# Eight instead of four tiles transposed by TensorE, the bias in 256-column pieces, two more factor sums on GpSimd

**Profiler page.** One profiled execution on the slowest core, in us unless ns is written; L12 is line 12 of the kernel. 1 busy time (PEld: TensorE's weight loads), 2 busy tenths in 40 slices (PEclk: granted clock), 3 DMA queues, 4 the chain that ended last, 5 costly groups with the idle time before them and its releaser, 6 DMA issues.

```text
span 211.6 us, 2238 instructions; the slowest of 8 cores (210.0 to 211.6 us)
## 1 busy us (share of the span) xinstructions
PE 112.8 (53%) x682; PEld 81.7 (39%) x682; DVE 161.1 (76%) x223; ACT 150.9 (71%) x238; POOL 125.5 (59%) x87
## 2 busy tenths in 40 slices
PE   5500033553610000000005999889999989899994
PEld 2100022532500000000004777445445778688883
DVE  0356679999999989989967999486999999551111
ACT  2399999999999808997958888398979792500000
POOL 1233485976965004999699819999997978000000
PEclk9999999999999999999999999999999999999999
DMA  4999999999999999999999999699991197711111
GB/s 128 248 331 308 347 317 336 333 352 334 327 347 339 339 327 356 325 350 341 259 307 336 341 342 311 237 240 328 322 350 71 23 193 139 197 50 51 53 50 50
DMA packets 17840, 54.68 MB, mean 258 GB/s; under 512 B 9378, under 2 KB 11426, under 8 KB 11812
## 3 DMA queue, kind: packets, MB, share of 16 engines
q1 hardware_dynamic: 17828, 54.54, 80.6%
HBM read 50.34 MB, written 2.10 MB: 248 GB/s over the span
## 4 chain that ended last, share of the span: by engine, by line
PE 33%; DMA 22%; DVE 22%; ACT 11%; issue 10%; SPq 1%; POOL 1%; ACTq 0%; DVEq 0%
PE ps_f L1009 15%; DMA f_hi<-fac 10%; DMA ctxo<-c_own 9%; DVE cmx L711 8%; PE ps_att L938 8%; PE ps_f L944 8%; ACT f_hi L552 4%; DMA xo<-x_own 3%; DVE sqm L716 3%; ACT ps_att L563 3%; PE ps_t L899 2%; ACT ps_f L563 1%; DVE dscr L835 1%; ACT xqT L658 1%; DVE xnT L739 1%
## 5 line engine op out<-in xcount | busy, mean ns | idle before, releaser
L1009 PE MATMUL ps_f<-f_hi,xnT 128*128 128x256 f16 x256 | 42.7, 273 | 1.6 <-issue 1.5
L899 PE MATMUL ps_t<-ident,nbuf 128*128 128x128 f32 x96 | 19.8, 375 | 35.9 <-POOL nbuf L467 24.2
L1009 PE MATMUL ps_f<-f_lo,xnT 128*128 128x256 f16 x128 | 34.9, 273 | 0.0
L899 PEld LDWEIGHTS ps_t<-ident,nbuf 128*128 128x128 f32 x96 | 16.1, 196 | 41.6 <-POOL nbuf L467 31.8
L716 DVE TENSOR_REDUCE sqm<-ps_att 128x1 f32<-128x1024 f32 x22 | 26.3, 1218 | 5.3 <-ACT ps_att L563 5.3
L938 PE MATMUL ps_att<-wq,xqT 128*128 128x512 bf16 x128 | 29.5, 379 | 1.3 <-DVE xo L808 1.3
L924 PE MATMUL ps_t<-ident,sc 128*128 128x128 f32 x4 | 1.5, 373 | 51.7 <-DVE sc L744 33.3
L1009 PEld LDWEIGHTS ps_f<-f_hi,xnT 128*128 128x128 f16 x256 | 25.0, 98 | 5.4 <-issue 2.3
L881 DVE SCALAR_TENSOR_TENSOR xo<-ps_f,sc,xo 128x256 f32<-128x256 f32 x16 | 7.7, 481 | 17.5 <-PE ps_f L1009 17.5
L924 PEld LDWEIGHTS ps_t<-ident,sc 128*128 128x128 f32 x4 | 0.6, 159 | 52.7 <-issue 51.5
L483 POOL TENSOR_TENSOR xo<-xo,dscr 128x1024 f32<-128x1024 f32 x8 | 18.9, 2363 | 0.1
(11 more groups left out here) (137 smaller groups left out, 338.9 us busy)
## 6 DMA issues: line engine op xcount, KB each, us to landing
stage<-x_rest SPq DMA_DIRECT2D x8, 1024.0 KB, 17.9
stage<-c_rest SPq DMA_DIRECT2D x8, 1024.0 KB, 14.6
stage<-fac SPq DMA_DIRECT2D x8, 1024.0 KB, 19.2
ctxo<-fac SPq DMA_DIRECT2D x6, 1024.0 KB, 12.4
xo<-x_own SPq DMA_DIRECT2D x4, 1024.0 KB, 11.8
ctxo<-c_own SPq DMA_DIRECT2D x4, 1024.0 KB, 22.3
wq<-x_rest SPq DMA_DIRECT2D x4, 1024.0 KB, 24.0
wq<-c_rest SPq DMA_DIRECT2D x3, 1024.0 KB, 14.8
```

The costliest lines, as they stand in the source:

```text
L899: last = pe.transpose(dst[:, k * P:(k + 1) * P], src[:, k * P:(k + 1) * P], ident[:, :])
L1009: last = pe.matmul(dst, nT[:, t, s, k * P:(k + 1) * P], ff[:, cb, k, :], start=(k == 0 and i == 0), stop=(k == KT - 1 and i == len(parts) ...
```

**Starting point.**

| | before |
|---|---|
| median of the runs | 213.4 us |
| the profiled execution, its own time | 213.38 us |
| its span, slowest core (3) | 211.6 us |
| spans of the 8 cores | 210.0 to 211.6 us |
| busy: PE, DVE, ACT, POOL | 112.8, 161.1, 150.9, 125.5 us |
| PE busy from 164 to 190 us | 23.60 of 26 us |
| PE busy from 190 to 211.6 us | 18.86 of 21.6 us |
| DVE busy from 150 to 164, 164 to 190 us | 13.09 of 14, 21.55 of 26 us |
| POOL busy from 150 to 164, 164 to 190 us | 12.51 of 14, 13.43 of 26 us |
| four transposing DMAs, from issue to landing | 4.3 to 4.4 us each |
| granted TensorE clock, mean of each core | 0.998 to 1.000 |

**Reference program.**

```python
def fp8_quant_dequant(x):                    # one scale for the whole tensor
    scale = 448.0 / max(max(abs(x)), 1e-12)
    return clip(x * scale, -448, 448).astype(float8_e4m3fn).astype(float32) / scale
def xattn(input, weight, bias):              # bias: the mask, zeros here
    return einsum('bmk,bkn->bmn', fp8_quant_dequant(input), fp8_quant_dequant(weight)) + bias
def ffn(x, factors, bias):                   # factors (8, 1024, 1024)
    return einsum('btd,rde->bte', x, factors) / sqrt(8) + bias

x = x + xattn(layernorm(x), ctx_2048, mask)  # x, ctx (4, 1024, 1024)
x = x + ffn(layernorm(x), factors, bias)
```

**Modification.** Tiles 4 to 7 are normalised into nbuf and transposed by TensorE as tiles 0 to 3 are (TURNED is 8), each between two products of the second layer; the four DMA transposes are gone. The bias is added by GpSimd in pieces of 256 columns: for the first column half after the result of a tile, and the store waits for it; for the second half before the result, as before. Factor units 13 and 14 are summed by GpSimd instead of VectorE, and the middle step of unit 12 moves to GpSimd too. The lists of steps are new for every engine. The code of the DMA transposes stays in the file, unused.

```diff
-TURNED = 4
+TURNED = 8
...
+BIAS_SEQ = [[int(w[6]) for w in at(POOL_ORDER, ('bias',)) if w[5] == str(cb)] for cb in range(2)]
...
 # store, SyncE
-                sp.wait_ge(res_done, g + 1)
+                if cb == 0:
+                    sp.wait_ge(biased[0], BIAS_SEQ[0].index(t) + 1)
+                else:
+                    sp.wait_ge(res_done, g + 1)
...
-            def add_bias(t):
-
-                po.wait_ge(bias_kept, 1)
-                po.wait_ge(n_done, t + 1)
-                if t >= TURNED:
+            def add_bias(cb, t):
+
+                if cb == 0:
+                    po.wait_ge(res_done, FFN_SEQ.index((0, t)) + 1)
+                else:
+                    po.wait_ge(bias_kept, 1)
+                    po.wait_ge(n_done, t + 1)
                     po.wait_ge(hi_done, t + 1)
-                po.tensor_tensor(xo[:, t, 0:OWN], xo[:, t, 0:OWN], biasb[:, :], ALU.add).then_inc(biased, 1)
+                own = slice(cb * BW, (cb + 1) * BW)
+                po.tensor_tensor(xo[:, t, own], xo[:, t, own], biasb[:, own], ALU.add).then_inc(biased[cb], 1)
...
 # result, VectorE
-                dve.wait_ge(biased, t + 1)
+                if cb == 1:
+                    dve.wait_ge(biased[1], BIAS_SEQ[1].index(t) + 1)
```

The lists from the last part of the kernel on (the earlier parts are reordered slightly as well):

```diff
 # TensorE
-    chunkend.0 suma.1 chunktop.0 chunkend.1 chunktop.1 sumb.1 chunkend.2 suma.2 sumb.2 chunktop.2 suma.3
-    chunkend.3 chunkend.4 chunkend.5 chunktop.3 sumb.3 chunktop.4 chunktop.5 chunktop.6 chunkend.6 chunktop.7
-    chunkend.7 product.2 turn.0 product.3 turn.1 product.4 turn.2 product.5 fmax.0 product.6 turn.3 product.7
-    second.00 second.01 second.02 second.03 second.04 second.05 fmax.1 second.07 second.06 second.15 second.13
-    second.11 second.10 second.16 second.14 second.17 second.12
+    chunkend.0 suma.1 chunktop.0 chunkend.1 chunktop.1 sumb.1 chunktop.2 chunkend.2 suma.2 chunktop.3 chunkend.3
+    sumb.2 chunktop.4 chunkend.4 suma.3 chunktop.5 chunkend.5 sumb.3 chunktop.6 chunkend.6 chunktop.7 chunkend.7
+    product.2 turn.0 product.3 turn.1 product.4 turn.2 product.5 fmax.0 product.6 turn.3 product.7 second.00
+    turn.4 second.01 turn.5 second.02 turn.6 second.03 turn.7 second.04 fmax.1 second.05 second.07 second.06
+    second.15 second.13 second.11 second.10 second.16 second.14 second.17 second.12
 # GpSimd
-    mask.6 fours.4 twos.4 fours.5 twos.5 fours.6 twos.6 round.x7 fours.8 ones.4 ones.5 ones.6 bias.0 twos.8
-    fours.9 less.x7 bias.1 twos.9 fours.10 twos.10 bias.2 ones.10 ones.9 way.1 fours.11 mask.7 twos.11 ones.11
-    ones.8 fours.12 ones.12 bias.3 bias.4 bias.5 bias.6 bias.7 way.2 way.3
+    less.x0 round.x1 round.x2 less.x1 less.x2 round.x3 less.x3 mask.5 mask.6 round.x5 round.x6 mask.7 less.x5
+    less.x6 fours.4 twos.4 fours.5 ones.4 twos.5 fours.6 ones.5 twos.6 round.x7 fours.8 ones.6 fours.9 twos.8
+    twos.9 fours.10 twos.10 ones.10 ones.9 fours.11 twos.11 ones.11 less.x7 way.1 fours.12 fours.13 fours.14
+    twos.14 twos.13 ones.14 ones.13 ones.8 bias.15 bias.00 bias.13 twos.12 ones.12 bias.01 bias.11 bias.02
+    bias.10 bias.03 bias.16 bias.04 way.2 bias.14 way.3 bias.05 bias.17 bias.07 bias.12 bias.06
 # VectorE
-    lessend.c6 roundtop.c7 roundend.c7 lesstop.c7 lessend.c7 add.0 add.1 inverse.0 ranks.7 add.2 inverse.1 low.0
-    inverse.2 add.3 low.1 ftop.0 add.4 inverse.3 low.2 inverse.4 fscale.0 add.5 flow.00 flow.01 add.6 inverse.5
-    low.3 ranks.13 low.4 inverse.6 add.7 result.00 low.5 result.01 twos.12 inverse.7 low.6 result.02 ranks.14
-    low.7 result.03 ranks.15 result.04 ftop.1 result.05 fscale.1 flow.10 result.07 flow.11 result.06 result.15
-    result.13 result.11 result.10 result.16 result.14 result.17 result.12
+    lessend.c6 roundtop.c7 roundend.c7 lesstop.c7 lessend.c7 add.0 add.1 inverse.0 ranks.7 inverse.1 low.0 add.2
+    ftop.0 add.3 inverse.2 low.1 add.4 inverse.3 low.2 inverse.4 fscale.0 add.5 flow.00 flow.01 inverse.5 add.6
+    low.3 inverse.6 add.7 result.00 low.4 result.01 inverse.7 low.5 ranks.15 low.6 result.02 result.03 ftop.1
+    low.7 result.04 fscale.1 result.05 flow.10 flow.11 result.07 result.06 result.15 result.13 result.11
+    result.10 result.16 result.14 result.17 result.12
 # ScalarE
-    offsetend.c6 scale.c7 offsettop.c7 offsetend.c7 above.x7 floor.x7 square.0 bound.00 norm.0 square.1 high.0
-    norm.1 square.2 high.1 bound.01 norm.2 square.3 high.2 square.4 norm.3 fhigh.00 fhigh.01 square.5 high.3
-    high.4 square.6 norm.4 high.5 norm.5 high.6 square.7 norm.6 bound.10 high.7 norm.7 bound.11 fhigh.10
+    offsetend.c6 scale.c7 offsettop.c7 offsetend.c7 above.x7 floor.x7 bound.00 square.0 norm.0 square.1 high.0
+    norm.1 bound.01 square.2 high.1 norm.2 square.3 high.2 square.4 norm.3 fhigh.00 fhigh.01 square.5 high.3
+    norm.4 square.6 high.4 norm.5 square.7 high.5 norm.6 bound.10 high.6 norm.7 bound.11 high.7 fhigh.10
     fhigh.11
```

More of the change, by code:

```diff
@@ L73 @@
 SCALAR_ORDER = """
[L74 to L78, removed]
@@ L79 @@
-    above.x2 offsettop.x4 floor.x2 offsetend.x4 offset.x3 above.x3 scale.x5 offset.x5 scale.x6 offset.x6
-    floor.x3 above.x5 above.x6 floor.x5 scale.x7 floor.x6 offset.x7 offsetend.c0 scaleend.c0 offsettop.c0
-    scaletop.c0 scale.c1 offsetend.c1 offsettop.c1 scale.c2 offsetend.c2 offsettop.c2 scale.c3 offsettop.c3
+    sum.0 sum.1 dev.0 dev.1 sum.2 sum.3 dev.2 dev.3 sum.4 sum.5 dev.4 sum.6 sum.7 dev.5 dev.6 dev.7 sum.8 sd.0
+    sum.9 dev.8 dev.9 sum.10 sum.11 dev.10 sum.12 dev.11 sum.13 sum.14 dev.12 dev.13 dev.14 sum.15 sum.16 dev.15
@@ new lines @@
+    sum.17 dev.16 dev.17 sum.18 sum.19 dev.18 dev.19 sum.20 sum.21 dev.20 sum.22 sum.23 dev.21 dev.22 dev.23
+    sum.24 sum.25 dev.24 dev.25 sum.26 sum.27 sum.28 dev.26 dev.27 dev.28 sum.29 sum.30 dev.29 sum.31 dev.30
+    dev.31 sroot.0 scale.x0 scale.x4 scale.x1 offset.x0 offsettop.x4 offset.x1 scale.x2 offsetend.x4 above.x1
+    offset.x2 floor.x1 scale.x3 above.x2 offset.x3 floor.x2 scale.x5 offset.x5 above.x3 floor.x3 scale.x6
+    above.x5 offset.x6 floor.x5 above.x6 scale.x7 floor.x6 offset.x7 offsetend.c0 scaleend.c0 scaletop.c0
@@ L82 @@
+    offsettop.c0 scale.c1 offsetend.c1 offsettop.c1 scale.c2 offsetend.c2 offsettop.c2 scale.c3 offsettop.c3
     offsetend.c3 scale.c4 offsettop.c4 offsetend.c4 scale.c5 offsettop.c5 offsetend.c5 scale.c6 offsettop.c6
-    offsetend.c6 scale.c7 offsettop.c7 offsetend.c7 above.x7 floor.x7 square.0 bound.00 norm.0 square.1 high.0
-    norm.1 square.2 high.1 bound.01 norm.2 square.3 high.2 square.4 norm.3 fhigh.00 fhigh.01 square.5 high.3
-    high.4 square.6 norm.4 high.5 norm.5 high.6 square.7 norm.6 bound.10 high.7 norm.7 bound.11 fhigh.10
+    offsetend.c6 scale.c7 offsettop.c7 offsetend.c7 above.x7 floor.x7 bound.00 square.0 norm.0 square.1 high.0
@@ L88 @@
 VECTOR_ORDER = """
[L89 to L93, removed]
+    keep.0 peak.0 peak.1 keep.1 peak.2 peak.3 peak.4 peak.5 peak.6 peak.7 root.0 peak.8 peak.9 take.0 ctx.0
+    peak.10 peak.11 take.1 peak.12 peak.13 take.2 peak.14 take.3 peak.15 peak.16 peak.17 take.4 ctx.1 peak.18
+    take.5 peak.19 peak.20 peak.21 peak.22 peak.23 take.6 ctx.2 peak.24 peak.25 take.7 peak.26 peak.27 peak.28
+    ctx.3 peak.29 peak.30 peak.31 xtop.0 xmax.0 xscale.0 ctx.4 ctx.5 ctx.6 ctx.7 roundend.x4 roundtop.x4 ctx.8
+    ctx.9 lesstop.x4 ctx.10 ctx.11 ctx.12 ctx.13 lessend.x4 ctx.14 ctx.15 ctx.16 ctx.17 ctop.0 cscale.0 alpha.0
     roundend.c0 lessend.c0 roundtop.c0 lesstop.c0 roundend.c1 roundtop.c1 lessend.c1 lesstop.c1 roundend.c2
@@ L102 @@
+    result.10 result.16 result.14 result.17 result.12
 """
 POOL_ORDER = """
-    fold.1 fold.3 fold.5 fold.7 fold.9 fold.11 xn.0 fold.13 xn.1 xn.2 fold.15 mask.0 xn.3 fold.17 mask.1 xn.4
-    xn.5 fold.19 fold.21 fold.23 xn.6 mask.2 xn.7 fold.25 fold.27 mask.4 fold.29 fold.31 floor.x0 mask.3
-    round.x0 less.x0 round.x1 less.x1 round.x2 less.x2 round.x3 less.x3 round.x5 round.x6 mask.5 less.x5 less.x6
-    mask.6 fours.4 twos.4 fours.5 twos.5 fours.6 twos.6 round.x7 fours.8 ones.4 ones.5 ones.6 bias.0 twos.8
@@ L108 @@
-    fours.9 less.x7 bias.1 twos.9 fours.10 twos.10 bias.2 ones.10 ones.9 way.1 fours.11 mask.7 twos.11 ones.11
-    ones.8 fours.12 ones.12 bias.3 bias.4 bias.5 bias.6 bias.7 way.2 way.3
+    fold.1 fold.3 fold.5 fold.7 fold.9 fold.11 xn.0 fold.13 xn.1 xn.2 xn.3 fold.15 mask.0 xn.4 fold.17 fold.19
+    xn.5 fold.21 fold.23 fold.25 xn.6 xn.7 fold.27 mask.1 fold.29 fold.31 mask.2 mask.4 floor.x0 mask.3 round.x0
+    less.x0 round.x1 round.x2 less.x1 less.x2 round.x3 less.x3 mask.5 mask.6 round.x5 round.x6 mask.7 less.x5
@@ L126 @@
     load.0 load.1 load.2 load.3 load.4 load.5 load.6 load.7 load.8 load.9 load.10 load.11 load.12 load.13
-    load.14 load.15 flip.4 store.0 flip.5 flip.6 flip.7 store.1 store.2 store.3 store.4 store.5 store.6 store.7
-    store.8 store.9 store.10 store.11 store.12 store.13 store.14 store.15
+    load.14 load.15 store.0 store.1 store.2 store.3 store.4 store.5 store.6 store.7 store.8 store.9 store.10
+    store.11 store.12 store.13 store.14 store.15
 """
```

(9 more changed lines are left out.)

**Forecast.** The prediction took TensorE to bound the kernel from 163.6 us to the end. It summed 0.5 us for transposes and 0.2 us of waiting, less 0.2 us gained, to 213.9 us, between 212.6 and 215.2 us.

**After the run.** The kernel now needs 0.57% more time.

The change makes the kernel slower by 0.6%: 214.42 us (median of 5 runs, 213.99 to 214.81) against 213.38 us (5 runs, 212.82 to 213.51), ratio 1.0057, 95% interval 1.0036 to 1.0078. The profiled execution took 214.79 us, its slowest core (4) has a span of 212.9 us; the other cores end at 209.7 to 212.6 us.

A forecast was written before the change was run, and what follows sets the result against it.

The forecast's parts named there:

- 0.5 us for the transposes: Second layer on TensorE: four transposes cost 3.5 us against about 3.0 us of standing still, moving the end 0.5 us later.
- 0.2 us for a wait for GpSimd: Before product 7: GpSimd's subtraction of x7 moves to about 160.2 us, so product 7 waits 0.2 us or a little more.
- 0.2 us gained earlier: TensorE before 159 us: the new order does the same work, nothing or a few tenths gained; 0.2 us taken off.
- GpSimd behind product 7: Factor sums end near 176.5 us on GpSimd, 4 us earlier than on VectorE, so the eight last products do not wait.
- taking two sums off VectorE removes the cause of the gaps: Second layer: TensorE's gaps come from VectorE being behind; two sums of 2.28 us leave it, removing their cause.

**Why the prediction was right, and where it was not.**

The prediction said 213.9 us, slower by 0.5 us; measured are 214.42 us and 1.04 us. The direction and the main mechanism were right: the transposes take more of TensorE's time than its gaps gave. Two steps did not hold, and the three terms of the sum were too small. The sum was 0.5 us for the transposes, 0.2 us for a wait for GpSimd, less 0.2 us gained earlier; on the slowest core they came to 0.65, 0.48 and 0.43 us. These errors cancel in part, and a later start of the slowest core (0.63 us in the profiled execution) was not in the sum, so that 213.9 us came this close to 214.42 us is in part luck.

**The main cause of the outcome.** Before, TensorE stood still for about 3.0 us in the 45.3 us from the first product of the second layer to the end of the last. The change lays four transposes there, and they take more than the gaps gave: 0.87 + 0.93 + 0.94 + 0.94 = 3.68 us. From 160.66 us TensorE is full, and product 7 to the last result takes 50.1 us where it took 49.47 us. That is 0.5 to 0.65 us of the loss, on every core. The step of the prediction was this one, with 3.5 us for the transposes and 0.5 us over the gaps; measured were 3.68 us and about 0.65 us. The strongest evidence that the transposes are what the stretch pays is a pair of kernels in one set of runs, both with less GpSimd work ahead of the last factor sums: with TensorE's transposes 211.00 us (1.0023 of before), with DMA transposes and the steps reordered for them 208.83 us (0.9923). The former takes 50.01 us from product 7 to the last result on cores where TensorE has no gap, so no order of the other engines' steps could make it shorter; the latter takes 47.5 to 48.3 us. The difference adds up: 3.68 us of transposes less, 1.11 to 1.84 us of waiting for the last DMA transpose more.

**The wait of product 7.** Predicted: the subtraction of x7 ends at about 160.2 us, and product 7 waits 0.2 us. It ended at 160.60 us, and by the interval from product 2 (21.99 us, against 21.51 us on the cores without a wait) product 7 of the slowest core waited 0.48 us; the wait is up to 1.26 us on others. What I did not see is why: GpSimd's steps from its start on factor unit 4 to the end of this subtraction take a fixed time (34.21 to 34.28 us on all eight cores), while TensorE's product 7 follows from product 2 (21.51 us without a wait), and the cores differ in how far one is ahead of the other. A forecast from one core's rows gives one number for a wait that is a distribution.

**The gain before product 7.** Predicted 0.2 us. The interval from product 2 to product 7 fell from 21.94 us to 21.51 us where GpSimd is not in the way, 0.43 us; before, TensorE waited 0.41 us for a low part of VectorE ahead of the third transpose, and that wait is gone. So on the slowest core, from product 2 on: 0.65 us for the transposes, 0.48 us for GpSimd, less 0.43 us: 0.70 us.

**Too narrow: GpSimd behind product 7.** The prediction let the factor sums end on GpSimd near 176.5 us and took this to be early enough for the eight last products. They ended at 177.5 us, and the last products did not wait, but GpSimd, with 137.3 us of work instead of 125.5 us, became a second chain that can set the end. Moving the subtraction of x7 ahead of the sums of units 10 and 11 took the wait of product 7 away on all eight cores, and a wait of 0.34 to 0.42 us came back, on the four cores with full clock, at the spread of the maximum (a small TensorE step, held up through ScalarE and VectorE by GpSimd's last factor unit): 213.00 us against 213.51 us for the changed kernel beside it, ratios 1.0041 and 1.0050 with intervals of 0.002 each way, so not resolved. With three bias pieces put behind the factor units as well, the ratio was 1.0023 (1.0008 to 1.0038), in another set of runs on another chip.

**Wrong: that taking two sums off VectorE removes the cause of the gaps.** Before, VectorE worked almost without a pause from 157 to 180.8 us, as the prediction read. But with the DMA transposes put back and everything else of the change kept, VectorE had two sums of 2.27 us less, and most of TensorE's gaps stayed: product 7 to the last result took 49.23 us on the two cores with full clock, instead of 49.47 us. VectorE then stood idle 1.60 us and 2.38 us for ScalarE, with the result and the sum that TensorE needed behind those waits in its list. With the lists of GpSimd, ScalarE, VectorE and TensorE reordered, the same work took 47.5 to 48.3 us. So the order of the steps kept the gaps open, and 4.5 us of relief bought 0.2 us until the order was changed; which list mattered most was not separated.

**What stays open.** 0.70 us are accounted for from product 2 on, on the slowest core of one execution, against 1.04 us between the medians. In the profiled execution the slowest core also started product 2 at 138.67 us, against 138.04 us before; the mean over the cores is 137.25 us against 137.28 us, and this execution was 0.37 us above the median. With the early lists of before put back the ratio stayed at 1.0048, against 1.0050 for the changed kernel beside it, so the new early order does not appear to be the reason. How late the latest core starts seems to follow the arrival of the factors; that was not isolated.

**What to carry to other kernels.**

Filling the gaps of an engine with new work is worth something only if the new work is shorter than the gaps; before moving work into them, find out whether the gaps close by reordering, since the step waited for may stand behind another wait in an in-order list, as it did here. When work is taken from one engine, look at what stands in front of the awaited step in its list, not at its busy time. An engine that is given the moved work must be followed to every place where it is waited for: taking away the first wait shows the next. In a kernel on several cores, compare intervals within a core, since the cores reached a stage up to 3.6 us apart (product 2, 135.1 to 138.7 us).

**What the runs showed of the hardware.**

When the changed kernel was run again, the granted clock fell on the four cores of one die while the other four kept it, in a stretch in which TensorE had worked without a gap for more than 20 us. Windows of core 4:

```profile
175.00:180.00 5.00, 4.98 (x47) 4.27 (x45) 2.75 (x9) 2.03 (x3) 3.73 (x6) 1.00 0.32 105
180.00:185.00 5.00, 5.00 (x45) 4.36 (x43) 3.27 (x4) 1.15 (x2) 2.76 (x3) 0.93 0.01 3
185.00:190.00 5.00, 5.00 (x41) 4.14 (x39) 0.97 (x2) 0.00 (x0) 2.40 (x4) 0.81 0.23 79
190.00:195.00 5.00, 5.00 (x47) 4.44 (x45) 0.61 (x2) 0.00 (x0) 0.00 (x0) 0.97 0.17 56
195.00:200.00 5.00, 5.00 (x48) 4.47 (x47) 0.84 (x2) 0.00 (x0) 0.00 (x0) 1.00 0.15 52
```

The clock goes from 1.00, its upper level of 2.4 GHz, to 0.81, which lies between that and the lower level of 1.2 GHz, and is back at 1.00 from 195 us on. Product 7 to the last result took 51.42 us there against 50.1 us on the four other cores. The Trainium skill, page "TensorE: Matmul & The Clock Gate", Part 1, names a peak-current limiter that takes a whole die to 13/16 of the clock; 13/16 is 0.8125, and the 0.81 on the four cores of one die agrees. The same page of the Trainium skill says that the limit holds while the load lasts; here the clock came back while TensorE was busy 5.00 of 5 us, and the measurement decides. These cores are left out of the table of intervals.

A transpose of a tile on TensorE, eight float32 transposes of 128x128, takes 0.87 to 0.94 us of TensorE's time, 0.11 to 0.12 us each, although the profile gives one of them a mean length of 275 ns in this stretch: they overlap, and in a full stretch the distance between starts is the cost. The Trainium skill, the same page, Part 4, gives about 275 ns for one 128x128 transpose of bf16 values in a kernel, and the length in the trace is the same for float32. By that length four tiles would have cost 8.8 us (an estimate: 32 times 275 ns), and the measured 3.68 us decides.
